# Attention in a two-layer decoder: the row extremum subtracted before the transpose, the exponential taken after it

## What was changed

The exponential moves behind the transpose. The minimum is subtracted first, in place on the biased scores in SBUF: for the even units of a slot by one GpSimd operation of 128x512 with the minimum broadcast, for the odd ones by two ScalarE operations of 128x256 (Identity with scale -1 and the minimum as bias). TensorE transposes the difference, and one ScalarE exponential of 128x512 reads the transposed tile from PSUM and writes it to SBUF. The tile `prob`, the two copies (ScalarE's and VectorE's) and their lag are gone; the ring of score tiles has 5 places for 4, that of transposed tiles 4 for 3. GpSimd's other operations get new places in its order.

```diff
-SC_RING, PROB_RING, PT_RING, V_RING = 4, 4, 3, 3
+SC_RING, PT_RING, V_RING = 5, 4, 3
-TURN_LAG, COPY_LAG, WEIGH_LAG = 2, 3, 4
-ACT_COPIES = (2, 3, 4, 5, 6, 7, 8, 9, 10, 11, 12, 13, 14, 15)
+TURN_LAG, WEIGH_LAG = 2, 4
+POOL_SHIFTS = (0, 2, 4, 6, 8, 10, 12, 14)
...
+def shifted_by_pool(unit):
+    return unit % UNITS in POOL_SHIFTS
...
             def rnn(k):                       # GpSimd
-                yield rnn_at(k, 0.3)
+                yield rnn_at(k, 0.15)
...
-                yield rnn_at(k, 0.99)
+                yield rnn_at(k, 0.52)
...
-                yield rnn_at(k, 0.97)
+                yield rnn_at(k, 0.58)
...
             def proj(k):                      # GpSimd
-                yield proj_at(k, 0.31)
+                yield proj_at(k, 0.15)
...
-                yield proj_at(k, 0.55)
+                yield proj_at(k, 0.50)
...
-                    yield proj_at(k, 0.16)
+                    yield proj_at(k, 0.60)
...
             def attention():                  # GpSimd
-                yield from ()
+                for unit in range(ALL_UNITS):
+                    if shifted_by_pool(unit):
+                        yield unit_at(unit + 0.6)
+                        k, u = divmod(unit, UNITS)
+                        pool.wait_ge(s_biased.sem, unit + 1)
+                        s = sc[:, unit % SC_RING]
+                        qt, hp = divmod(u, H // 2)
+                        least = mneg[:, k % 2, qt * H + hp:(qt + 1) * H:H // 2].unsqueeze(2).to_broadcast([P, 2, S])
+                        nc.gpsimd.tensor_tensor(s, least, s, ALU.subtract).then_inc(shifted_pool.sem, 1)
...
             def attention():                  # ScalarE
-                def turned_copy(unit):
-                    act.wait_ge(p_turned.sem, unit + 1)
+                def exps(unit):
+                    act.wait_ge(s_turned.sem, unit + 1)
                     if unit >= PT_RING:
                         act.wait_ge(pv_done.sem, unit - PT_RING + 1)
-                    nc.scalar.copy(pT[:, unit % PT_RING], bank[TURN + unit % 2][:]).then_inc(pT_act.sem, 1)
-
-                for unit in range(ALL_UNITS):
-                    yield unit_at(unit)
...
-                        last = nc.scalar.activation(prob[:, unit % PROB_RING, j], sc[:, unit % SC_RING, j], ACT.Exp, scale=-1.0,
-                                                    bias=mneg[:, k % 2, col:col + 1])
...
+                    nc.scalar.activation(pT[:, unit % PT_RING], bank[TURN + unit % 2][:], ACT.Exp).then_inc(pT_ready.sem, 1)
+
+                for unit in range(ALL_UNITS + TURN_LAG):
+                    if unit < ALL_UNITS and not shifted_by_pool(unit):
+                        k, u = divmod(unit, UNITS)
+                        for j in range(2):
+                            yield unit_at(unit + 0.4 + 0.3 * j)
+                            if j == 0:
+                                act.wait_ge(s_biased.sem, unit + 1)
+                            col = u // (H // 2) * H + u % (H // 2) + j * (H // 2)
+                            last = nc.scalar.activation(sc[:, unit % SC_RING, j], sc[:, unit % SC_RING, j], ACT.Identity, scale=-1.0,
+                                                        bias=mneg[:, k % 2, col:col + 1])
+                        last.then_inc(shifted_act.sem, 1)
+                    yield unit_at(unit + 0.9)
+                    if unit >= TURN_LAG:
+                        exps(unit - TURN_LAG)
...
-                def turn_probs(unit):         # TensorE
-                    pe.wait_ge(p_ready.sem, unit + 1)
+                def turn_scores(unit):
+                    k, u = divmod(unit, UNITS)
+                    by_pool = sum(shifted_by_pool(n) for n in range(u + 1))
+                    if shifted_by_pool(unit):
+                        pe.wait_ge(shifted_pool.sem, shifted_pool.at(k, by_pool))
                     else:
-                        pe.wait_ge(pT_dve.sem, pT_dve.at(k, u + 1 - by_act))
+                        pe.wait_ge(shifted_act.sem, shifted_act.at(k, u + 1 - by_pool))
                     if unit >= 2:
-                        wait_copied(unit - 2)
+                        pe.wait_ge(pT_ready.sem, unit - 1)
                     for j in range(2):
                         for kt in range(NT):
-                            last = nc.tensor.transpose(bank[TURN + unit % 2][:, tok(NT * j + kt)], prob[:, unit % PROB_RING, j, tok(kt)], ident[:])
-                    last.then_inc(p_turned.sem, 1)
+                            last = nc.tensor.transpose(bank[TURN + unit % 2][:, tok(NT * j + kt)], sc[:, unit % SC_RING, j, tok(kt)], ident[:])
+                    last.then_inc(s_turned.sem, 1)
...
                 def weigh(unit):
-                    wait_copied(unit)
+                    pe.wait_ge(pT_ready.sem, unit + 1)
...
             def attention():                  # VectorE
-                def turned_copy(unit):
-                    dve.wait_ge(p_turned.sem, unit + 1)
-                    if unit >= PT_RING:
-                        dve.wait_ge(pv_done.sem, unit - PT_RING + 1)
-                    nc.vector.tensor_copy(pT[:, unit % PT_RING], bank[TURN + unit % 2][:]).then_inc(pT_dve.sem, 1)
...
                     if unit >= SC_RING:
-                        dve.wait_ge(p_ready.sem, unit - SC_RING + 1)
+                        dve.wait_ge(s_turned.sem, unit - SC_RING + 1)
```

More of the change, by code:

```diff
@@ L75, in columns @@
     return int(np.prod(shape))
-def copied_by_act(unit):
-    return unit % UNITS in ACT_COPIES
+def shifted_by_pool(unit):
+    return unit % UNITS in POOL_SHIFTS
 def together(*lanes):
@@ L207, in decoder @@
         mneg = sb("mneg", [P, 2, NT * H])
-        prob = sb("prob", [P, PROB_RING, 2, S])
         pT = sb("pT", [P, PT_RING, 2 * S])
@@ L310, in decoder @@
         s_biased = sig("s_biased", UNITS)
[L311 to L314, removed]
+        shifted_pool = sig("shifted_pool", len(POOL_SHIFTS))
+        shifted_act = sig("shifted_act", UNITS - len(POOL_SHIFTS))
+        s_turned = sig("s_turned", UNITS)
+        pT_ready = sig("pT_ready", UNITS)
         pv_done = sig("pv_done", UNITS)
@@ L898, in scores @@
                     last.then_inc(s_psum.sem, 1)
-                def wait_copied(unit):
+                def turn_scores(unit):
                     k, u = divmod(unit, UNITS)
-                    by_act = sum(copied_by_act(n) for n in range(u + 1))
-                    if copied_by_act(unit):
-                        pe.wait_ge(pT_act.sem, pT_act.at(k, by_act))
-                    else:
-                        pe.wait_ge(pT_dve.sem, pT_dve.at(k, u + 1 - by_act))
-                def turn_probs(unit):
-                    pe.wait_ge(p_ready.sem, unit + 1)
+                    by_pool = sum(shifted_by_pool(n) for n in range(u + 1))
+                    if shifted_by_pool(unit):
+                        pe.wait_ge(shifted_pool.sem, shifted_pool.at(k, by_pool))
+                    else:
+                        pe.wait_ge(shifted_act.sem, shifted_act.at(k, u + 1 - by_pool))
                     if unit >= 2:
-                        wait_copied(unit - 2)
+                        pe.wait_ge(pT_ready.sem, unit - 1)
                     for j in range(2):
                         for kt in range(NT):
-                            last = nc.tensor.transpose(bank[TURN + unit % 2][:, tok(NT * j + kt)], prob[:, unit % PROB_RING, j, tok(kt)], ident[:])
-                    last.then_inc(p_turned.sem, 1)
+                            last = nc.tensor.transpose(bank[TURN + unit % 2][:, tok(NT * j + kt)], sc[:, unit % SC_RING, j, tok(kt)], ident[:])
+                    last.then_inc(s_turned.sem, 1)
                 def weigh(unit):
@@ L954, in attention @@
                     if TURN_LAG <= unit < ALL_UNITS + TURN_LAG:
-                        turn_probs(unit - TURN_LAG)
+                        turn_scores(unit - TURN_LAG)
             def outcome(k):
@@ L1380, in attention @@
                     last.then_inc(s_biased.sem, 1)
[L1381 to L1387, removed]
             def choose_steps(place):
```

## What the kernel has to compute

```python
# _L0_xattn_ref(query, key_, value, distances, ...): SQ = SK = 256, h = 16, d = 8
q = (query @ Wq.T + bq) * d ** (-0.5)
k = key_ @ Wk.T + bk
v = value @ Wv.T + bv
scores = jnp.einsum('bhqd,bhkd->bhqk', q, k)
distance_bias = -jnp.log(distances + 1e-09) * jnp.abs(distance_scaling)
scores = scores + distance_bias[:, None, :, :]
attn = jax.nn.softmax(scores, axis=-1)
out = jnp.einsum('bhqk,bhkd->bhqd', attn, v)
...
x = x + _L0_attn_ref(_layernorm(x), ...)                      # a gated recurrence ("rnn")
x = x + _L0_xattn_ref(_layernorm(x), ctx, ctx, dist, ...)     # the attention above
x = x + _L0_ffn_ref(_layernorm(x), ...)                       # 8 experts, top 2, limited capacity
...                                                           # second layer: linear attention, mLSTM, 8 experts
```

## Where the time went without the edit

| | |
|---|---|
| median of 3 runs | 390.0 us (389.67 to 390.62) |
| profiled execution, slowest core | 388.2 us (all cores 385.3 to 388.2 us) |
| mean granted TensorE clock of the dies | 0.947 and 0.941 of full speed |
| TensorE busy | 354.2 us (91%) |
| ScalarE busy | 249.8 us (64%) |
| VectorE busy | 243.5 us (63%) |
| GpSimd busy | 71.6 us (18%) |

### Its profile

The page is one execution under the profiler, slowest core; times in us unless marked ns, Lnnn a source line. Parts: engine busy times, 40 slices in busy tenths (PEclk is TensorE's granted clock), DMA queues, the critical chain, the costliest instruction groups (busy, mean ns, idle before and its releaser), DMA issues.

```text
span 388.2 us, 8262 instructions; the slowest of 8 cores (385.3 to 388.2 us)
## 1 busy us (share of the span) xinstructions
PE 354.2 (91%) x2788; PEld 272.3 (70%) x2788; DVE 243.5 (63%) x973; ACT 249.8 (64%) x559; POOL 71.6 (18%) x96
## 2 busy tenths in 40 slices
PE   5775499999999999999999999999998997769997
PEld 3654377777777877777777777777776776467896
DVE  4256479578879758867866867666553676455211
ACT  1661188888888878789878878976882230413542
POOL 3140250151240150231214103000000231021000
PEclk9987589999999999999999999999998699958999
DMA  7603528628147128306005303924040000000000
GB/s 188 222 27 98 107 64 199 189 65 199 53 109 178 30 57 164 95 15 159 8 3 113 67 1 86 238 71 111 2 110 1 0 2 0 0 2 0 3 0 14
DMA packets 26114, 29.56 MB, mean 76 GB/s; under 512 B 2764, under 2 KB 21460, under 8 KB 24792
## 3 DMA queue, kind: packets, MB, share of 16 engines
q1 hardware_dynamic: 26072, 29.03, 29.7%
HBM read 24.70 MB, written 4.33 MB: 75 GB/s over the span
## 4 chain that ended last, share of the span: by engine, by line
PE 79%; DVE 8%; ACT 4%; DMA 4%; issue 2%; POOL 2%; SPq 1%; POOLq 0%; DVEq 0%
PE bank L915 19%; PE bank L938 18%; PE bank L896 8%; PE bank L1001 7%; PE bank L835 6%; PE bank L1170 4%; PE bank L1020 4%; DMA kr<-bounce_k 2%; PE bank L971 2%; PE bank L814 1%; PE bank L844 1%; ACT nb L656 1%; PE bank L873 1%; DVE mix L1554 1%; DVE n_rnn_xn L1229 1%
## 5 line engine op out<-in xcount | busy, mean ns | idle before, releaser
L1378 DVE CUSTOM_DVE_ANT_0 mix<-bank,nb 128x256 f32<-128x256 f32 x256 | 98.3, 420 | 45.7 <-PE bank L896 39.6
L692 ACT ACTIVATE prob<-mix,mneg 128x256 f32<-128x256 f32 x256 | 119.3, 507 | 6.6 <-DVE mneg L1378 6.1
L915 PE MATMUL bank<-rnn_pack,prob 128*128 128x128 f32 x512 | 84.2, 287 | 0.0
L938 PE MATMUL bank<-pT,v_pad 128*32 128x128 f32 x1024 | 80.8, 279 | 0.1
L679 ACT COPY pT<-bank 128x512 f32<-128x512 f32 x112 | 65.4, 584 | 15.8 <-PE bank L915 14.9
L915 PEld LDWEIGHTS bank<-rnn_pack,prob 128*128 128x128 f32 x512 | 54.1, 141 | 25.2 <-issue 21.4
L938 PEld LDWEIGHTS bank<-pT,v_pad 128*32 128x32 f32 x1024 | 46.4, 109 | 28.3 <-issue 25.3
L896 PE MATMUL bank<-kr,qr 72*128 72x256 bf16 x256 | 49.9, 278 | 3.5 <-DMA kr<-bounce_k 3.4
L896 PEld LDWEIGHTS bank<-kr,qr 72*128 72x128 bf16 x256 | 25.4, 101 | 10.1 <-DMA kr<-bounce_k 3.8
L835 PE MATMUL bank<-n_rnn_xnT,rnn_pack 128*128 128x256 f32 x96 | 30.9, 432 | 1.6 <-ACT n_rnn_xnT L634 0.9
L1001 PE MATMUL bank<-w_down,hid 128*128 128x128 f32 x256 | 31.1, 275 | 0.0
(11 more groups left out here) (251 smaller groups left out, 470.8 us busy)
## 6 DMA issues: line engine op xcount, KB each, us to landing
qr<-bounce_q SPq DMA_DIRECT2D x24, 192.0 KB
kr<-bounce_k SPq DMA_DIRECT2D x24, 192.0 KB
w_up<-in_w_up SPq DMA_DIRECT2D x8, 512.0 KB, 8.2
w_down<-in_w_down SPq DMA_DIRECT2D x8, 512.0 KB, 9.6
nb<-in_dist SPq DMA_DIRECT2D x8, 256.0 KB, 7.2
bounce_q<-qk_p SPq DMA_DIRECT2D x8, 192.0 KB, 2.1
bounce_k<-qk_p SPq DMA_DIRECT2D x8, 192.0 KB, 2.3
later_pack<-in_later_pack SPq DMA_DIRECT2D x1, 1028.5 KB
```

The lines of the kernel that those rows point to most:

```text
L692: last = nc.scalar.activation(prob[:, unit % PROB_RING, j], sc[:, unit % SC_RING, j], ACT.Exp, scale=-1.0, bias=mneg[:, k % 2, col:col + 1])
L915: last = nc.tensor.transpose(bank[TURN + unit % 2][:, tok(NT * j + kt)], prob[:, unit % PROB_RING, j, tok(kt)], ident[:])
L938: last = nc.tensor.matmul(bank[VALUE][g * GROUP:(g + 1) * GROUP, to:to + P], window, pT[:, unit % PT_RING, tok(NT * j + kt)], start=first, ...
L1378: last = nc.vector.tensor_tensor_reduce(sc[:, unit % SC_RING, j], bank[SCORE + unit % 2][:, j * S:(j + 1) * S], nb[:, k, qt], 1.0, BIG, AL ...
```

## Timing with the edit

New time over old: 1.038, so slower.

| | before | after |
|---|---|---|
| median | 389.84 us (389.62 to 390.62) | 404.82 us (402.29 to 406.73) |
| profiled execution, slowest core | 388.2 us | 399.9 us, in an execution that took 402.29 us |
| TensorE busy, 60 to 300 us | 238.01 us | 230.64 us |
| ScalarE busy, 60 to 300 us | 194.29 us | 147.72 us |

The ratio is 1.038 with a 95% interval of 1.0336 to 1.0425: the kernel got slower by 15 us. All eight profiled cores agree (398.7 to 399.9 us, with granted clocks of 0.940 to 0.949), so it is no matter of one core. Two cores took 399.9 us: the page is that of core 7, the views by time are those of core 2.

What follows compares the result with a forecast made beforehand. The prediction took TensorE to bound the kernel from 60 to 300 us. At most 0.7 us won on its waits, less a part for the first unit's longer shift, gave -0.5 us: 389.5 us, range 386.0 to 394.0.

Steps and rivals of the forecast that it cites:

- the list of what lies on the path: TensorE's weight loads waited 3.6 us for exponentials, 2.6 us for copies; nearly all stays, at most 0.7 us to win.
- the sum: At most 0.7 us won on TensorE's waits, partly taken back by the first unit's GpSimd shift: -0.5 us.
- TensorE does set the pace: From 60 to 300 us TensorE bounds the kernel, busy 40.0 of 40 us in three stretches.
- 55 us: ScalarE's work falls from 24.4 to 17.5 us a slot, 55 us less over eight slots.
- 74 to 91 us for GpSimd: GpSimd gains 64 subtractions of 128x512, some 10 us a slot, for which it has room.
- 11.1 us in the prediction: VectorE loses its copies of the transposed tile, 11.1 us of work.
- The other side that the prediction named, 395 us by GpSimd's queue: Subtractions late behind GpSimd's waits for VectorE's casts idle TensorE, 0.7 us for each of seven slots; slower: chance 0.24.

## Review

### Why the prediction was wrong

The prediction put the time at 389.5 us, within 386.0 to 394.0 us, and forecast no change. The kernel went from 389.84 to 404.82 us, a ratio of 1.038 (1.0336 to 1.0425).

**What set the loss: the place of the exponential in ScalarE's program.** A step is the work of one unit, 16 of them to a slot, and an operation's position says where in the step it stands in its engine's program (0 is the start, 1 the next step's). Before, ScalarE copied a transposed tile three steps behind its scores (a lag of three), a step after TensorE had transposed it. After, the exponential that reads it stands two steps behind, at position 0.9, so it waits for transposes that TensorE makes at the end of the same step. ScalarE sat idle ahead of it for 91.8 us in all, where the old copies had 15.8 us. ScalarE keeps its order, so all that stood behind an exponential was late too, above all two small copies of transposed rows, of 0.37 us each, that TensorE needs for the projections and the recurrence. TensorE waited 5.9 us for these two between 60 and 300 us, where before it never did. Three slots grew from 32.07 to 33.83 us each, and the attention as a whole by 11.3 us (214.26 to 225.57 us, from the first slot's output product to the last one's).

- Moving these two copies ahead of the exponential brought these slots back to 32.07 to 32.25 us and undid 7.5 of the 11.3 us (397.08 us, ratio 1.0163).
- Moving the exponential from position 0.9 to 1.3 of its step, and nothing else, undid 9.4 us: ratio 1.0045, with 1 in its interval.
- Giving ScalarE's copies of the kernel before that same lag and place, with no other part of the change, made it slower by a ratio of 1.0331 (1.0281 to 1.0382), with the same two waits of TensorE (8.0 us).

**The step that failed** is the list of what lies on the path. The prediction counted TensorE's waits for the tiles that the change rewrites, 6.2 us before, and concluded that "nearly all of this is the cost of the wait itself, which stays, since the new code waits as often". For those tiles that nearly held: TensorE's weight loads waited 2.4, 0.4 and 4.9 us for ScalarE's and GpSimd's subtractions and the exponential, 7.7 us in 30 waits. What the sum put at nothing, without a reason, was ScalarE's other work, which stands behind the new reader of the transposes: TensorE's idle time for two copies that the diff does not touch, and for the experts' activations, and with it most of the 11.3 us. That ScalarE's waits cost nothing before was the merit of a lag of three steps, and the diff takes that lag away.

**What held.** TensorE does set the pace, and its list of products is the same, in the same order. ScalarE did lose much work: 194.29 us of busy time between 60 and 300 us became 147.72 us. Over the whole span it lost 43.0 us (249.8 to 206.8 us) where the prediction had 55 us: it multiplied counts by mean durations, though ScalarE's operations overlap (before, 256 exponentials of 0.507 us were 119.3 us of busy time). That this is worth next to nothing also held: with all subtractions put on ScalarE, 191.79 us of work in the same 240 us, the kernel took 400.71 us in a single execution, no more than with them shared. The prediction's 74 to 91 us for GpSimd were 67.1 us (1.05 us each). VectorE lost its copies, 11.1 us in the prediction, yet its busy time went from 243.5 to 244.6 us: with no subtraction on GpSimd it was 234.4 us, so the subtractions took back what the copies had freed, by a way that the next paragraph shows.

**The other side that the prediction named, 395 us by GpSimd's queue, gave the wrong mechanism.** It said that a subtraction would queue behind GpSimd's waits for VectorE's casts. TensorE's weight loads waited 0.4 us for GpSimd's subtraction in the whole attention, and GpSimd itself waited 133.3 us ahead of its subtractions for VectorE's minimum, so it had room. GpSimd does have a share, through VectorE. VectorE's `n_att_xn` took 391 ns before, 611 ns after, and 365 ns with no subtraction on GpSimd. One pair in the timeline of the kernel after ends with the subtraction beside it (131.80 + 1.33 = 133.13 us against 131.97 + 1.08 = 133.05 us); the same pair took 0.60 us in the kernel before (at 128.86 us):

```profile
131.80 1.33 DVE L1226 TENSOR_SCALAR n_att_xn<-x_in,n_att_mv,n_att_rstd 128x128 f32<-128x128 f32 x2
...
131.97 1.08 POOL L575 TENSOR_TENSOR mix<-mneg,mix 128x512 f32<-128x512 f32 x1
133.05 0.41 DVE L1304 TENSOR_TENSOR v_pad<-bank,att_pack 128x256 f32<-128x256 f32 x1
```

The Trainium skill, in "SBUF — State Buffer", section "SBUF: two separate sides", says that VectorE and GpSimd share a pair of ports by an exclusive lock, which VectorE needs for an operation with two SBUF inputs or in a mode that uses both ports, and that the loser waits out the other's whole instruction. The times of this pair agree (0.60 us before, 1.33 us here, with its end 0.08 us behind the subtraction's); which mode it runs in, no trace here shows. The price in the kernel's time is small: 1.9 us are left with the exponential moved, and 1.8 us go when GpSimd subtracts nothing. TensorE's one wait of 1.1 us for `v_pad`, in the first slot, stays in the former and is gone in the latter.

**What adds up and what stays open.** Of 11.3 us, 7.5 are the two copies, 1.9 the rest of the work behind the exponential (the expert activations, for which TensorE waited twice, in the last two slots), 1.9 what is left, most likely GpSimd's effect on VectorE. Of this last share 1.4 us lie in the first slot (29.93 us before, 31.34 us with the exponential moved), where `v_pad` is late; it rests on two runs that agree, and wasn't isolated from the ring sizes or from the new places in GpSimd's order.

The medians are 15 us apart where the profiled cores are 11.7 us apart. In later executions of the kernel after one core was behind the others (404.4 us at a granted clock of 0.932, where the rest took 398.6 to 401.2 us). Such cores are no mark of the change: the kernel before, run again, had one of 391.8 us at 0.927 among cores from 385.6 us on. But an idle time of TensorE seems able to bring one about. With the two copies moved, all eight profiled cores have the wait of 1.1 us for `v_pad`, and on one of them alone the granted clock fell behind it, from 1.00 (98 to 102 us) to 0.67 and then to 0.50, its lower level (106 to 110 us), and the first slot took 34.52 us where it was 31.3 us on the other seven. Whether the idle times of the kernel after make this more frequent stays open.

### What to carry to other kernels

When a diff moves the reader of a PSUM tile, read its lag: put the place of the reader in its engine's program beside the place of the writer in the other's, and then list what stands behind the reader. An engine that is idle for a third of the time can still stall the busiest one, by standing idle at the wrong entry of its queue, and its busy share doesn't show it. The idle time ahead of the group that waits (15.8 us before, 91.8 us after) is a sign to follow, but no price: it was 81.7 us with the two copies moved and 7.5 of 11.3 us regained, 62.8 us with the exponential moved and 9.4 us regained, and 57.4 us in the kernel before with ScalarE's copies two steps behind, which lost as much as the change. The price is what the busiest engine waits for behind it (5.9 us for the two small copies, none before). There is a window on both sides: position 0.9 two steps behind was too early (33.83 us a slot), 1.3 two steps behind fitted (32.06 to 32.24 us), and 0.58 three steps behind was too late for the product that reads the result (seven waits, 5.0 us in all).

### What the runs showed of the hardware

An idle time of TensorE in the trace understates its stall: after, the two waits of a slot show 0.51 and 0.73 us, but the time from the start of the product before to that of the waiting one grew by 0.66 and 0.89 us, and the slot is 1.76 us longer (the two products behind the waits take the missing 0.21 us). Compare starts, since the ends are modelled.

VectorE's operation of 128x512 with two SBUF inputs (the gated recurrence input) took 691 ns before, 1,052 ns with GpSimd subtracting beside it, and 692 ns with the subtractions on ScalarE, while its reduction with one operand in PSUM stayed at 418 to 420 ns in all of them: two operations of one engine, and only one of them was slowed by GpSimd. A single one of the slowed kind took 1.24 us (from 154.45 us, beside a subtraction from 154.10 to 155.14 us).
